# Longer zero-fill runs, blank copies in halves over the whole table stage, gamma and beta loaded later: a graph and mixture-of-experts kernel

### What does this kernel compute?

```python
# x (6250, 256); src, dst, edge_weight (206250,), dst ascending
h = layernorm(x)
for k in range(2):                                  # two hops
    h = segment_sum(edge_weight[:, None] * h[src], dst, 6250)
    output = output + h @ W[k]
x = x + output + bias
t = layernorm(x)                                    # then 16 experts, best 2 of each token
moe = sum over the 2 chosen e: softmax weight * (relu(t @ w1[e] + b1[e]) @ w2[e] + b2[e])
x = x + layernorm(t + moe) * gamma + beta
```

### What does the change do?

The tile `zeros` grows from 256 to 896 numbers per partition, and a fill writes runs of 896 numbers (3584 bytes) instead of 224. Each expert's blank copy is split in two of half the rows, 33 copies in all instead of 17, and they are issued in the windows c = 5 to 37 instead of 17 to 33. Gamma and beta have no tiles of their own any more; they are loaded into a part of `tot_all`, after the ring's last row and column pieces have been used, and VectorE waits for them before it adds beta.

```diff
+ZEROS = 7 * P
+BLANKS = 2 * X + 1
...
+        gamma_sb = used[:, 4 * P:4 * P + D]
+        beta_sb = used[:, 4 * P + D:4 * P + 2 * D]
...
-        zeros = sb("zeros", [P, 256])
+        zeros = sb("zeros", [P, ZEROS])
...
-        gamma_sb = sb("gamma_sb", [P, D])
-        beta_sb = sb("beta_sb", [P, D])
...
         def fill_window(eng, w):
             wait(eng, zeroed[w % ZS], 16 * (w // ZS))
-            eng.dma_start(adj_w[w, :, 0:W * P].rearrange("p (a b) -> p a b", b=224),
-                          over(zeros[:, :], 0, [[0, W * P // 224], [1, 224]])).then_inc(zeroed[w % ZS], 16)
-
-        def blank_slots(eng, e):
-
-            first, tiles = (e * CAP, CAP // P) if e < X else (X * CAP, SPARE)
+            eng.dma_start(adj_w[w, :, 0:W * P].rearrange("p (a b) -> p a b", b=ZEROS),
+                          over(zeros[:, :], 0, [[0, W * P // ZEROS], [1, ZEROS]])).then_inc(zeroed[w % ZS], 16)
+
+        def blank_slots(eng, k):
+
+            e, half = k // 2, CAP // P // 2
+            first, tiles = (e * CAP + (k % 2) * half * P, half) if e < X else (X * CAP, SPARE)
...
-            for target, row in ((bias_sb, gnn_bias), (gamma_sb, gamma), (beta_sb, beta), (gate_b_sb, gate_b)):
+            for target, row in ((bias_sb, gnn_bias), (gate_b_sb, gate_b)):
...
                 if i == 0:
                     sp.wait_ge(a_used, W * (W // PIECE) + sum(len(jobs) for jobs in COLUMNS))
+                    for target, row in ((gamma_sb, gamma), (beta_sb, beta)):
+                        sp.dma_start(target, as_row(row).partition_broadcast(P)).then_inc(affine_in, 16)
...
-                    if c - LEAD - 1 >= 12 and c - LEAD - 13 <= X:
+                    if c - LEAD - 1 < BLANKS:
                         act.wait_ge(blank_out, 48)
-                        blank_slots(act, c - LEAD - 13)
+                        blank_slots(act, c - LEAD - 1)
...
             def add_bias(g, row):
+                if row is beta_sb:
+                    dve.wait_ge(affine_in, 32)
```

More of the change, by code:

```diff
@@ L128 @@
 CAP = -(-N // P) * P + P
+BLANKS = 2 * X + 1
+assert CAP // P % 2 == 0
 STEPS = (2 * N + X * (P - 1)) // P
@@ L354, in build @@
         gw_in = sem("gw_in")
+        affine_in = sem("affine_in")
         ends_copied = sem("ends_copied")
@@ L583, in _ @@
                 load_w1(s, expert_of(s))
-            sp.wait_ge(slots_blank, 16 * (X + 1))
+            sp.wait_ge(slots_blank, 16 * BLANKS)
             for b in range(3):
@@ L651, in _ @@
                                                 tot_all[:, col:col + 1], None).then_inc(put[c % 4], 16)
-            pool.wait_ge(slots_blank, 16 * (X + 1))
+            pool.wait_ge(slots_blank, 16 * BLANKS)
             for i in range(PAIRS):
@@ L736, in _ @@
                 act.wait_ge(blank_out, 48)
-                for e in range(X + 1):
-                    blank_slots(act, e)
+                for k in range(BLANKS):
+                    blank_slots(act, k)
             with act.Else():
@@ L1018, in keep_column @@
                 return dve.tensor_tensor(g_pair, col_bank[q % CB][:, 0:n * D].rearrange("p (n d) -> p n d", d=D), g_pair, ALU.add).then_inc(col_kept, 1)
-            dve.wait_ge(params_in, 96)
+            dve.wait_ge(params_in, 64)
             dve.wait_ge(ln_applied, W)
@@ L1326, in rank @@
                 pe.matmul(target, ones[:, 0:r], routed[i % 2][:, 0:n, :].rearrange("p n e -> p (n e)"), start=False, stop=True).then_inc(tok_ranked, 1)
-            pe.wait_ge(params_in, 96)
+            pe.wait_ge(params_in, 64)
             for i in range(PAIRS + 2):
```

### What does the profiler show before the change?

One profiled execution on the slowest core, in us unless ns is written; L12 is line 12 of the kernel. 1 busy time (PEld: TensorE's weight loads), 2 busy tenths in 40 slices (PEclk: granted clock), 3 DMA queues, 4 the chain that ended last, 5 costly groups with the idle time before them and its releaser, 6 DMA issues.

```text
span 3152.0 us, 35665 instructions
## 1 busy us (share of the span) xinstructions
PE 2756.7 (87%) x11082; PEld 1936.5 (61%) x11082; DVE 1254.9 (40%) x3060; ACT 363.9 (12%) x950; POOL 1771.7 (56%) x1835
## 2 busy tenths in 40 slices
PE   3996678587887789899999999999889996999985
PEld 1475555364655556566555555444578886999974
DVE  7566433243443424434444433300144333333338
ACT  2600000000000000000000000000034342333330
POOL 4777777777777777777777777730022223332220
PEclk9998888798999899999999999999999997999998
DMA  9796456878888888875666665332355546888865
GB/s 269 150 334 219 150 183 203 291 268 302 313 298 311 289 304 315 298 237 171 184 179 179 184 177 141 83 85 82 130 180 166 169 133 201 247 247 249 249 203 195
DMA packets 490717, 675.29 MB, mean 214 GB/s; under 512 B 91640, under 2 KB 397509, under 8 KB 488098
## 3 DMA queue, kind: packets, MB, share of 16 engines
q1 hardware_dynamic: 230888, 367.72, 38.1%
q10 hardware_dynamic: 197546, 276.62, 25.8%
q0 software_dynamic: 62096, 28.66, 3.6%
HBM read 476.41 MB, written 304.14 MB: 248 GB/s over the span
## 4 chain that ended last, share of the span: by engine, by line
PE 79%; DMA 9%; issue 5%; DVE 3%; DVEq 1%; ACT 1%; ACTq 1%; SPq 0%; POOL 0%; POOLq 0%
PE row L1260 32%; PE row L1263 15%; PE col L1286 8%; DMA room<-adj 8%; PE col L1273 7%; PE row L1362 6%; PE col L1371 6%; PE row L1223 2%; DMA adj<-zeros 1%; PE eq L1353 1%; DVEq L1193 1%; PE row L1315 1%; DVE room L1201 0%; DVE stats L1174 0%; ACTq L687 0%
## 5 line engine op out<-in xcount | busy, mean ns | idle before, releaser
L650 POOL DMA_INDIRECT adj<-tot_all,idx_all x1612 | 1554.3, 964 | 526.4 <-issue 488.1
L1260 PE MATMUL row<-room 128*128 128x512 f32 x2352 | 1038.9, 602 | 136.9 <-issue 136.2
L1260 PEld LDWEIGHTS row<-room 128*128 128x128 f32 x2352 | 454.1, 194 | 695.2 <-issue 692.8
L1263 PE MATMUL row<-room 128*128 128x256 f32 x2450 | 539.7, 380 | 4.8 <-DMA room<-adj 4.8
L1263 PEld LDWEIGHTS row<-room 128*128 128x128 f32 x2450 | 467.5, 191 | 90.1 <-issue 28.5
L1007 DVE TENSOR_TENSOR room<-row,room 128x256 f32<-128x256 f32 x49 | 20.8, 425 | 974.6 <-PE row L1263 974.6
L1273 PE MATMUL col<-room 128*128 128x256 f32 x1190 | 281.3, 396 | 102.7 <-DMA room<-adj 94.0
L661 POOL DMA_INDIRECT slot_in<-room,pos_t x98 | 95.4, 974 | 440.3 <-DVE pos_t L1104 417.5
L1273 PEld LDWEIGHTS col<-room 128*128 128x128 f32 x1190 | 234.0, 199 | 147.4 <-DMA room<-adj 100.5
L667 POOL DMA_INDIRECT moe_out<-room x113 | 120.6, 1067 | 317.9 <-DVE room L1161 313.8
L1286 PE MATMUL col<-room 128*128 128x256 f32 x1260 | 293.7, 392 | 6.3 <-DMA room<-adj 5.5
(11 more groups left out here) (174 smaller groups left out, 1614.4 us busy)
## 6 DMA issues: line engine op xcount, KB each, us to landing
room<-adj SPq DMA_DIRECT2D x422, 448.0 KB, 4.9
adj<-zeros ACTq DMA_DIRECT2D x45, 3136.0 KB, 19.3
slot_in<-blank ACTq DMA_DIRECT2D x16, 6450.0 KB
room<-in_L_ffn_w SPq DMA_DIRECT2D x113, 512.0 KB, 4.4
room<-adj SPq DMA_DIRECT2D x155, 256.0 KB, 6.4
adj<-tot_all,idx_all POOLq DMA_INDIRECT x1612
room<-slot_in SPq DMA_DIRECT2D x113, 129.0 KB, 2.7
room<-in_L_ffn_b SPq DMA_DIRECT2D x113, 128.0 KB, 4.0
```

The source lines that it names most:

```text
L650: pool.indirect_dma_start(adj[:, :], bass.IndirectOffsetOnAxis(ap=idx_all[:, col:col + 1], axis=0), tot_all[:, col:col + 1], None).then_in ...
L1260: last = pe.matmul(row_bank[w % 2][:, :].rearrange("p (h d) -> p h d", h=2), block_, yz(s), start=(s == 0), stop=(s == W - 1))
L1263: last = pe.matmul(row_bank[w % 2][:, D:2 * D], block_, yz(s)[:, 1, :], start=(s == 0), stop=(s == W - 1))
```

### What were the times without the change?

| | |
|---|---|
| time, median of 3 | 3150.76 us (3150.61 to 3154.32) |
| profiled execution, its own time | 3153.9 us |
| span of the profiled execution | 3152.0 us |
| TensorE matmul busy | 2756.7 us (87%) |
| GpSimd busy | 1771.7 us (56%) |
| VectorE busy | 1254.9 us (40%) |
| DMA packets | 490717, 675.29 MB |
| mean granted TensorE clock | 0.946 |

### What was expected?

TensorE was taken as paced by GpSimd's puts to about 500 us and never idle from about 1357 to 2249 us; 3151 - 60 (backlog returned) - 5 (first fills) = 3086 us, with 3050 to 3125 us 8 times in 10.

### What happened to the run time?

New time over old: 1.0718, so slower.

The change made the kernel slower: 3380.17 us (median, 3372.62 to 3381.99) against 3152.54 us on the same chip, a ratio of 1.0718 (95% interval 1.0699 to 1.0736), or 228 us. The profiled execution of the changed kernel has a span of 3380.1 us, TensorE matmul busy 2807.1 us, GpSimd busy 1768.9 us, a mean granted TensorE clock of 0.922 and 359005 DMA packets for the same 675.29 MB. The fills did lose their packets (49 fills of 896 instead of 3584 packets are 131,712 fewer); the time went the other way. How much of the 228 us that makes, no run separates.

The account below looks back on a forecast made before the run.

Parts of the forecast that it names:

- the pace of the puts: Up to about 500 us GpSimd's puts pace TensorE; the fixed column plan keeps it about 24 us behind them at best.
- the change halves the copy in each of these windows: Between 550 and 1350 us, where blank copies run and the 117 us backlog grew, each window's copy is halved.
- the term of 60 us: Of TensorE's 117 us backlog by window 28, at most 93 us can return; about 60 us estimated to return.
- the DMA share of 0.87: Between 550 and 1350 us, where the blank copies run, DMA share is 0.87 against 0.63 before them.
- the fills become cheaper in DMA time: In the windows where the backlog grew, the change makes the fills cheaper in DMA time; no separate size given.
- other copies move to windows with slack: Other copies move to windows 0 to 10, where TensorE has 8 to 16 us of slack per window.
- The strongest way to the other side: Half copies hold up rings and puts in 33 windows, not 17; four more 10 us stalls: 3190 us; slower 0.06.
- what is lost by window 28 is carried to the end: TensorE is never idle from about 1357 to 2249 us, so its 117 us backlog at window 28 is carried whole.
- a full ring: Other copies move to windows 28 to 31, where a full ring holds over 20 us of work.
- the second term: The first two fills head the chain with 30.64 us; longer runs were expected to take about 5 us less.
- Gamma and beta moved nothing: Loading gamma and beta later was expected to move nothing on the chain.

### Why was the prediction wrong?

The forecast was 3086 us, 65 us faster than before; the kernel took 3380.17 us, 228 us slower.

**The main cause.** The blank copies, which write blank rows over the experts' parts of `slot_in`, run on few DMA engines, and cutting them into halves left each half as long as a whole. A whole copy had 50 tiles outermost and went to 10 of the 16 engines; a half has 25 tiles and went to 5 (at most 10, then at most 5 of its packets were under way at a time). Each engine has 15 packets of 44032 bytes in both cases (150 over 10, 75 over 5). A copy ran 31.6 us before and a half 38.2 us after (30.8 us with the copies changed alone), and there were 33 of them instead of 17. Beside them the loads of the blocks of `adj` that TensorE multiplies (ring loads) came late: the column jobs waited 259.4 us for theirs instead of 94.0. The Trainium skill, page "DMA: Bandwidth & Descriptors", section "Why a DMA increments its semaphore by 16 and not by 1", says that a transfer takes the largest number of engines up to 16 that divides the outermost size of both sides; the traces agree, with 10 for 50 and 5 for 25. With nothing changed but the cuts, 20 and 30 tiles instead of 25 and 25, the copies went to 10 and 15 engines and the kernel took 3109.05 us: 271 us less than with the change as made, at the same bytes, packets, windows and number of copies. With 16 pieces outermost and packets of 8256 bytes, so with more engines and shorter packets together, a half copy ran 13.4 us and the kernel took 3079.57 us.

**Why it became so much.** VectorE prepares the indices for GpSimd's puts four windows ahead, but behind the rows and columns that TensorE delivers. The prediction took the pace of the puts as given; in the changed kernel TensorE's delay reached them, GpSimd waited 242.9 us for indices instead of 5.1, and the last put started at 2309.8 us instead of 2081.8, 228 us late.

**The step that failed: "the change halves the copy in each of these windows".** It halved its bytes, and the term of 60 us to be gained rests on the time of a copy going with its bytes; what came in its place was a half that ran 38.2 us instead of the 16 of half a copy, and a loss of 228 us. The records of the kernel before had the number of packets under way, and the diff had the factors 50 and 25. The prediction took the DMA share of 0.87 as a sign of where the copies hurt; it is a mean over 16 engines, and afterwards it fell to 0.66 while the waits grew.

**The step that the fills become cheaper in DMA time.** They did, and with the copies on few engines it cost time. With the new fills, the later load of gamma and beta and the copies as before, a fill landed in 13.5 us instead of 19.3, and the kernel took 3259.97 us, 105 us more than before. With everything changed but the fills' runs it took 3241.88 us, so that their longer runs cost 138 us beside the half copies. There TensorE's column jobs waited 65.9 us for their loads, with the longer runs 259.4 us. With the copies on 16 engines, on the other hand, the whole change with its long fill runs gained 75 us. So of the 228 us some 90 are the copies' alone, and the other 138 came with the faster fills beside them.

How the two meet is shown in part. A copy follows its fill in one queue, and with the new fills and old copies its first packet came 15 us after its issue instead of 38 (medians). It was not under way for longer: two or more of its packets for 430 us in all, against 446. But while copies were under way, row loads moved about 12.5 KB per us instead of 21.5, and all loads of SyncE's queue together about 29 instead of 36.5. GpSimd's wait for indices grew from 5.1 to 113.5 us there, behind TensorE's delay and not behind late edge lists. That the copies now fall on other ring loads is a reading, and no run isolated it: whether the moment of the copy or the way in which the queues take turns decides stays open. So does the effect of the long fill runs beside copies on 16 engines, for which only the sum was measured.

**The step that other copies move to windows with slack.** The copies in windows 0 to 10 were to fit into the waits for puts. They did not stay there: a half copy held its 5 engines for most of a window of about 42 us, and the edge lists of the next window stood behind it in ScalarE's queue. With the copies changed alone, in the kernel before, VectorE waited 422.3 us for edge lists, TensorE's column jobs waited 189.9 us instead of 8.5 for rows that VectorE keeps, and the kernel took 3245.18 us, 90 us more. This way to the loss, a queue in which the next window's loads stand behind the copy, was not in the prediction at all.

**Packet length.** With the half copies still on 5 engines but in runs of 8256 bytes the kernel took 3226.33 us (one execution), 154 us less than with packets of 44032 bytes. TensorE's wait for column loads fell from 259.4 to 39.9 us, the longest of them from 23.3 to 4.3 us, beside packets of 0.312 us instead of 1.6; the wait for edge lists grew, from 217.0 to 453.1 us. So both the number of engines and the length of the packets carry the loss, in different ways. The Trainium skill, the same page, section "Queues, rings and completion order", says that an engine takes turns between its queues, and that a turn drains one packet, typically some 9 to 17 descriptors; what is called a packet in this document is a single run of bytes, so one such turn can hold many of them. The shorter waits agree in direction; no run shows the turns themselves, nor whether a load waits for one long run at a time or for several in a row.

**What held.** The strongest way to the other side was named: copies that hold up rings and puts in 33 windows instead of 17. It was priced at 3190 us, four more stalls of 10 us, and a slower kernel was given a chance of 0.06; it came, with 3380 us. That what is lost by window 28 is carried to the end held: 203 us late there, 228 us at window 48 and at the end. The 25 us between are against the prediction, which let a full ring cover the copies in those windows. In the run with 16 engines, where half a copy is really a shorter copy, window 28 came 75 us earlier and so did the end; the forecast's gain of 65 us was near what that kernel gained, but that is not the kernel it was made for. GpSimd's first put went out at 30.6 us instead of 35.3, the 5 us of the second term. Gamma and beta moved nothing: with them and the copies changed but the fills' runs as before, the kernel took 3241.88 us, against 3245.18 us for the copies alone.

### What carries over to other kernels?

Before a transfer is resized, look at the factors of its outermost dimension: the packets under way at a time show how many DMA engines it uses, and a cut from 50 to 25 rows of tiles took away half of the engines with half of the bytes. A large copy that runs beside small, urgent loads wants a multiple of 16 outermost and short runs, and nothing urgent behind it in the same queue; in these runs more engines alone gave back 271 us, short runs alone 154. Ask too whether the work that sets the pace (here GpSimd's puts) waits, some windows back, for the engine that is late. A DMA share is a mean over the engines: where it falls while loads land later, look for a transfer on few of them.

### What did the runs show of the hardware that was not expected?

- A copy whose tiles are written as four runs of 33024 bytes went out as three packets of 44032 bytes per tile: adjacent runs were joined and cut anew, so the runs in the source text were not those on the chip. Interleaving or reordering them kept runs of 8256 bytes apart.
- While a half copy held 5 engines, column loads of 256 KB took a median of 26.1 us to land in the changed kernel, against 6.4 before; in the run on 16 engines column jobs waited 3.8 us in all.
- Fewer and longer packets for the fills (896 of 3584 bytes instead of 3584 of 896 bytes each) shortened a fill from 19.3 to 13.5 us and made the kernel 105 us slower beside copies on 10 engines. The copy behind the fill in its queue sent its first packet 15 us after its issue instead of 38 (medians).
- Issuing a copy kept ScalarE's queue for a median of 35.9 us before, 44.4 with the copies changed alone, 32.2 in the changed kernel, 1.4 with whole copies behind the long fill runs and 0.6 for half copies on 16 engines behind them. The issue itself can be what holds up the next window: 19.6% of the chain with the copies changed alone.
